# A second order for the same instructions on four engines of a fused two-layer kernel

## The chip, the cores and the metric

The kernel runs on the eight cores of one Trainium2 chip. Each core works on one sequence of 512 rows of 128 values, with its own copy of all weights; the cores exchange nothing. The metric is the device time in microseconds (us) of the slowest core. Inside a core five engines run their own programs in order and meet only at semaphores: TensorE (PE, products; PEld its weight loads), VectorE (DVE), ScalarE (ACT), GpSimd (POOL) and SyncE (SP, which only issues DMAs here).

## The reference

Each sequence `x` (512 x 128, float32) goes through four parts, each with a normalization before and after it and a residual around it:

```python
x = x + norm(linear_attention_stack(norm(x)))   # 6 layers, 8 heads of 16, hidden width 512
x = x + norm(spiking_mlp(norm(x)))              # relu^2, then 5 steps of a threshold unit
x = x + norm(state_space(norm(x)))              # in, long convolution by Fourier transforms, out
x = x + norm(gated_mix(norm(x)))                # sigmoid(r) * (relu(k)^2 @ Wv)
# a layer of the stack, on xn = norm(x)*w + b:
q, k, v = xn @ wq, xn @ wk, xn @ wv             # softmax of q along a head, of k along the sequence
x = (q @ (k.T @ v)) @ wo + bo + x
h = (norm(x)*w2 + b2) @ w1                      # 128 -> 512
x = leaky_relu(h) @ w2_ + x                     # 512 -> 128
```

The convolution's kernel is `k[d, t] = sum_n C*dB * exp(A*dt*t)`, 64 states for each of 128 channels.

## The kernel before, in words

All activations stay in SBUF as 128 channels x 512 positions, cut into two halves of 256 positions. The index `i` of most steps is `2*layer + half`, from 0 to 11; six layers give twelve items. The program of each engine is written out by hand as one long list of calls, and that list is the order of the engine; every call first waits for its semaphores and then issues its instructions. There is no scheduler at run time.

On TensorE a *wide* product has 256 columns and fp32 operands: `variance1` and `variance2` (mean of squares), `keys`, `attend`, four `hidden` and four `second` for each item. Steps with 128 columns are `queries`, `values`, `context`, `merge` and the transposes (`weights_turn`, `queries_turn`). *Narrow* products have 8 columns (`kernel_slice(0..63)`, which build the convolution's kernel while the stack runs) or 1 column (`hidden_bias_product(l, 0..3)`, which turn the offset of layer `l` into a bias). The narrow ones hang on little, so the lists place them where TensorE would else wait. `warm(n)` issues n products of zeros with 512 columns in bf16 into a bank that nobody reads then.

An attention phase runs like this: `residual2` of the layer before (DVE) gives `XS`; ACT squares it (`square1`), TensorE sums (`variance1`), ACT makes `RS` with a logarithm and an exponential (`root1`). DVE makes `KN` from `keys` and `XN` (`normal1`); POOL turns `XN` into `XA` (`affine`); from `XA` come queries and values. Softmax pieces go over DVE and ACT; POOL's `joint_least`, `joint_sum` (tiles `MIN`, `KSR`, `KST`) join the two halves, `queries_scale` makes `QN`. DVE's `gains` (`KRC`, `GAIN`), `merge_first` (`MA`) and `merge_second` (`MM`) end the phase; `attend` needs `MM`, `residual1` follows, then the wide products of `hidden` and `second` run densely. POOL also folds weights ahead of time (`fold_attention` makes `KF`, `fold_first` makes `W1F`, `centre` subtracts the column means from a layer's weights) and computes the sixteen arguments `exponents(c)` (tile `E2`), each of which ACT exponentiates in `powers(c)`; `kernel_slice(i)` needs `powers(i // 4)`.

After the stack comes the tail, a chain with less to fill it: `spiking_*`, `count`, `spectrum`, `transform`, `inverse`, `project_out`, then `tail_variance(SHIFT, h)`, `key`, `gate`, `value`, `gated_centre`, `tail_variance(GATED, h)` and `last_turn`, with `warm` calls in its gaps. SP's list of loads and stores has no part in the change.

In the trace all products of TensorE stand under the helper's line L251 (transposes L255), ACT's under L660 and L663; one fp32 product has two records.

Of the kernel before, what the change touches and what calls it, by code (L numbers as in the profile page):

```python
# [100 lines left out]
def build(nc, x, layers, bo, dp, bins_, early, ssm, tail, out):  # L101
    ctx = ExitStack()
    with ctx:
# [145 lines left out]
        def _(pe):  # L249
# [241 lines left out]
            start(); warm(1); input_turn(0); input_turn(1); warm(1); variance1(0); variance1(1)  # L491
            hidden_bias_product(0, 0); hidden_bias_product(0, 1); hidden_bias_product(0, 2); hidden_bias_product(0, 3)
            keys(0); keys(1); output_bias(0); queries(0); values(0); hidden_bias_product(1, 0); weights_turn(0)
            hidden_bias_product(1, 1); hidden_bias_product(1, 2); hidden_bias_product(1, 3); weights_turn(1)
            values(1); context(0); queries(1); context(1); queries_turn(0); merge(0); merge(1); output_bias(1)
            attend(0); input_centred_turn(0); input_centred_turn(1); hidden(0, 0); queries_turn(1); variance2(0)
            hidden(0, 2); warm(2); attend(1); hidden(0, 1); hidden(0, 3); hidden(1, 0); hidden(1, 1); variance2(1)
            second(0, 0); hidden(1, 2); hidden(1, 3); second(0, 1); second(0, 2); second(0, 3); second(1, 0)
            second(1, 1); second(1, 2); variance1(2); second(1, 3); keys(2); variance1(3); hidden_bias_product(2, 0)
            hidden_bias_product(2, 1); hidden_bias_product(2, 2); hidden_bias_product(2, 3); weights_turn(2); keys(3)  # L500
            values(2); queries(2); kernel_slice(0); kernel_slice(1); context(2); weights_turn(3); values(3)
            output_bias(2); queries(3); kernel_slice(2); context(3); merge(2); kernel_slice(3); queries_turn(2)
            merge(3); hidden_bias_product(3, 0); attend(2); hidden_bias_product(3, 1); hidden_bias_product(3, 2)
            hidden_bias_product(3, 3); hidden(2, 0); queries_turn(3); hidden(2, 1); variance2(2); attend(3)
            hidden(2, 2); hidden(2, 3); hidden(3, 0); hidden(3, 1); variance2(3); hidden(3, 2); hidden(3, 3)
            second(2, 0); second(2, 1); second(2, 2); second(2, 3); second(3, 0); second(3, 1); second(3, 2)
            second(3, 3); kernel_slice(4); variance1(4); keys(4); output_bias(3); variance1(5); kernel_slice(5)
            kernel_slice(6); keys(5); kernel_slice(7); kernel_slice(8); queries(4); values(4); weights_turn(4)
            queries(5); values(5); context(4); kernel_slice(9); kernel_slice(10); weights_turn(5); kernel_slice(11)
            hidden_bias_product(4, 0); kernel_slice(12); kernel_slice(13); context(5); merge(4)  # L510
            hidden_bias_product(4, 1); queries_turn(4); merge(5); hidden_bias_product(4, 2); queries_turn(5)
            kernel_slice(14); kernel_slice(15); attend(4); attend(5); kernel_slice(16); kernel_slice(17); hidden(4, 0)
            variance2(4); hidden(5, 0); hidden(4, 2); hidden(4, 1); variance2(5); hidden(4, 3); hidden(5, 1)
            hidden(5, 2); hidden(5, 3); second(4, 0); second(4, 1); second(4, 2); second(4, 3); second(5, 0)
            second(5, 1); second(5, 2); variance1(6); second(5, 3); keys(6); kernel_slice(18); kernel_slice(19)
            kernel_slice(20); hidden_bias_product(4, 3); variance1(7); keys(7); weights_turn(6); values(6); queries(6)
            kernel_slice(21); kernel_slice(22); context(6); queries(7); values(7); output_bias(4); weights_turn(7)
            kernel_slice(23); merge(6); kernel_slice(24); context(7); kernel_slice(25); kernel_slice(26)
            kernel_slice(27); merge(7); queries_turn(6); kernel_slice(28); kernel_slice(29); kernel_slice(30)
            attend(6); kernel_slice(31); kernel_slice(32); kernel_slice(33); queries_turn(7); hidden(6, 0)  # L520
            variance2(6); attend(7); hidden(6, 2); hidden(6, 1); hidden(6, 3); variance2(7); hidden(7, 2)
            hidden(7, 0); hidden(7, 1); hidden(7, 3); second(6, 0); second(6, 1); second(6, 2); second(6, 3)
            second(7, 0); second(7, 1); second(7, 2); variance1(8); second(7, 3); kernel_slice(34); kernel_slice(35)
            keys(8); hidden_bias_product(5, 0); hidden_bias_product(5, 1); variance1(9); kernel_slice(36); queries(8)
            keys(9); values(8); kernel_slice(37); hidden_bias_product(5, 2); kernel_slice(38); weights_turn(8)
            queries(9); values(9); context(8); weights_turn(9); kernel_slice(39); hidden_bias_product(5, 3)
            kernel_slice(40); context(9); merge(8); kernel_slice(41); queries_turn(8); merge(9); kernel_slice(42)
            kernel_slice(43); kernel_slice(44); kernel_slice(45); attend(8); output_bias(5); kernel_slice(46)
            kernel_slice(47); queries_turn(9); hidden(8, 0); hidden(8, 1); attend(9); variance2(8); hidden(8, 2)
            hidden(9, 0); variance2(9); hidden(8, 3); hidden(9, 2); hidden(9, 1); hidden(9, 3); second(8, 0)  # L530
            second(8, 1); second(8, 2); second(8, 3); second(9, 0); second(9, 1); second(9, 2); second(9, 3)
            variance1(10); keys(10); kernel_slice(48); kernel_slice(49); variance1(11); kernel_slice(50); keys(11)
            kernel_slice(51); kernel_slice(52); kernel_slice(53); queries(10); values(10); weights_turn(10)
            queries(11); kernel_slice(54); kernel_slice(55); values(11); weights_turn(11); kernel_slice(56)
            kernel_slice(57); kernel_slice(58); context(10); context(11); kernel_slice(59); kernel_slice(60)
            merge(10); merge(11); queries_turn(10); kernel_slice(61); kernel_slice(62); queries_turn(11); attend(10)
            kernel_slice(63); attend(11); hidden(10, 0); hidden(10, 1); hidden(10, 2); variance2(10); variance2(11)
# [3 lines left out]
            spiking_first(0, 2); spiking_first(0, 3); tail_variance(SPIKING, 0); spiking_first(1, 2)  # L541
            spiking_first(1, 0); spiking_first(1, 1); spiking_first(1, 3); tail_variance(SPIKING, 1)
            spiking_second(0, 0); spiking_second(0, 1); spiking_second(0, 2); spiking_second(0, 3)
            spiking_second(1, 0); spiking_second(1, 1); spiking_second(1, 2); spiking_second(1, 3); spectrum(2)
            count(0); spectrum(3); count(1); tail_variance(COUNT, 0); tail_variance(COUNT, 1); spectrum(4)
            spectrum(5); tail_variance(STATES_IN, 0); tail_variance(STATES_IN, 1); spectrum(6); project_in(0)
            project_in(1); spectrum(7); spectrum(8); output_offset(); transform(0); transform(1); inverse(2)
            inverse(0); inverse(3); inverse(1); warm(6); project_out(0); project_out(1); tail_variance(STATES_OUT, 0)
            tail_variance(STATES_OUT, 1); warm(7); tail_variance(SHIFT, 0); tail_variance(SHIFT, 1); key(0); gate(0)
            key(1); gate(1); value(0); value(1); gated_centre(0); gated_centre(1); tail_variance(GATED, 0)  # L550
            tail_variance(GATED, 1); warm(1); warm(1); warm(1); warm(4); warm(1); last_turn(0); last_turn(1)

        @block.gpsimd
        def _(pool):
# [89 lines left out]

            constants(); fold_attention(0); centre_offsets(); affine(0); centre(0); affine(1); joint_least(0)
            joint_sum(0); queries_scale(0); fold_first(0); centre(1); fold_attention(1); queries_scale(1); centre(2)
            centre(3); exponents(0); affine(2); affine(3); centre(4); joint_least(1); fold_attention(2); joint_sum(1)
            queries_scale(2); exponents(1); fold_first(1); queries_scale(3); fold_attention(3); exponents(2)
            exponents(3); exponents(4); fold_first(2); fold_first(3); fold_attention(4); exponents(5); centre(5)
            exponents(6); exponents(7); affine(4); affine(5); exponents(8); joint_least(2); joint_sum(2)  # L650
# [621 lines left out]
```

## Time and profile before

| | us |
|---|---|
| median of 3 runs | 198.13 |
| lowest and highest of them | 178.72, 198.64 |
| the profiled execution | 179.02 |
| its span on the slowest core (core 5) | 177.2 |
| spans of the eight cores | 174.6 to 177.2 |
| busy on core 5: PE, PEld, DVE, ACT, POOL | 164.0, 134.3, 107.6, 115.5, 53.7 |

The span runs from the first to the last instruction of a core; the 1.82 us between span and time lie outside it. Busy time of TensorE counts records whose ends are modelled, so it shows where TensorE waits, not how well it works. The granted clock is the share of 2.4 GHz that TensorE was given: 1.00 is that level, 0.50 is 1.2 GHz.

### The profile page before, as it was taken

Reading aid. Unit: us, or ns where it says so; the run is one execution under the profiler, and the core shown is the slowest. Engines: PE = TensorE matmul, PEld = TensorE weight load, DVE = VectorE, ACT = ScalarE, POOL = GpSimd, SP = SyncE. Lnnn points to the kernel's source line nnn. Section 1 sums busy time; section 2 is a strip of 40 time slices with the busy share of each in tenths; the row PEclk is TensorE's granted clock in tenths of the full one; section 3 lists DMA queues with packets and bytes.
Section 4 is the critical chain, followed back from the end, with each engine's and each line's share of the span. In section 5 each row is a group of like instructions: output and inputs, shape, how many; then the busy total and the mean of one; then the engine's idle time right before and its main releaser. Section 6 shows DMA issues by size and latency. Waiting matters only on the chain.

```text
span 177.2 us, 2917 instructions; the slowest of 8 cores (174.6 to 177.2 us)
## 1 busy us (share of the span) xinstructions
PE 164.0 (93%) x935; PEld 134.3 (76%) x935; DVE 107.6 (61%) x333; ACT 115.5 (65%) x317; POOL 53.7 (30%) x101
## 2 busy tenths in 40 slices
PE   7699998979999999999999999999999778986993
PEld 2279686968889988998898889978788568643751
DVE  0798968895558363745467255967567487634132
ACT  2467578837977887649878786569792930156572
POOL 2158805769957001549075003400000000000000
PEclk9999999999999999999999999999999999998799
DMA  4999996000000000000000000000000000000002
GB/s 118 264 321 313 360 353 229 7 2 0 4 0 0 4 2 0 0 0 6 0 0 0 4 0 0 0 2 4 2 0 0 0 0 4 0 0 0 0 0 59
DMA packets 2690, 9.10 MB, mean 51 GB/s; under 512 B 242, under 2 KB 1651, under 8 KB 2548
## 3 DMA queue, kind: packets, MB, share of 16 engines
q1 hardware_dynamic: 2530, 8.67, 15.5%
q10 hardware_dynamic: 146, 0.27, 0.5%
q8 instruction: 7, 0.11, 0.3%
q14 instruction: 7, 0.06, 0.1%
HBM read 8.67 MB, written 0.26 MB: 50 GB/s over the span
## 4 chain that ended last, share of the span: by engine, by line
PE 75%; DVE 12%; ACT 6%; DMA 3%; issue 2%; ACTq 0%; DVEq 0%
PE PS L251 72%; PE PS L255 3%; DMA XIN<-in_x 3%; ACT LV L660 2%; ACT RS L660 2%; ACT SQ L660 1%; ACT E L660 1%; DVE GAIN L972 1%; DVE XLN L907 1%; DVE CT L967 1%; DVE MM L983 1%; DVE MA L978 1%; DVE KN L1067 1%; ACT QE L660 0%; DVE IST L898 0%
## 5 line engine op out<-in xcount | busy, mean ns | idle before, releaser
L251 PE MATMUL PS<-SQ,MEAN 128*128 128x256 f32 x76 | 23.8, 399 | 2.7 <-ACT SQ L660 2.4
L251 PE MATMUL PS<-XS,W1F 128*128 128x256 f32 x96 | 24.1, 382 | 0.2 <-DVE XS L988 0.2
L251 PE MATMUL PS<-HL,LAYER 128*128 128x256 f32 x96 | 22.6, 380 | 0.0
L660 ACT ACTIVATE LV<-PS,EPSC 128x256 f32<-128x256 f32 x36 | 16.9, 470 | 5.6 <-PE PS L251 5.3
L251 PEld LDWEIGHTS PS<-HL,LAYER 128*128 128x128 f32 x96 | 17.7, 189 | 3.1 <-ACT HL L660 0.2
L251 PEld LDWEIGHTS PS<-XS,W1F 128*128 128x128 f32 x96 | 17.5, 190 | 3.1 <-issue 0.7
L251 PEld LDWEIGHTS PS<-SQ,MEAN 128*128 128x128 f32 x76 | 12.7, 189 | 7.9 <-ACT SQ L660 6.5
L251 PEld LDWEIGHTS PS<-CE,E 128*128 128x128 f32 x128 | 18.0, 191 | 0.7
L597 POOL TENSOR_SCALAR XA<-XN,LAYER 128x256 f32<-128x256 f32 x12 | 6.6, 551 | 35.4 <-DVE XN L940 35.4
L251 PE MATMUL PS<-CE,E 128*128 128x8 f32 x128 | 16.8, 236 | 0.0
L660 ACT ACTIVATE RS<-LV 128x256 f32<-128x256 f32 x38 | 15.8, 417 | 1.2
L586 POOL TENSOR_TENSOR E<-LA,CONST 128x512 f32<-128x512 f32 x16 | 16.4, 1039 | 0.0
L660 ACT ACTIVATE SQ<-XS 128x256 f32<-128x256 f32 x26 | 10.8, 414 | 8.3 <-DVE XS L988 5.7
L251 PE MATMUL PS<-LAYER,XA 128*128 128x128 f32 x96 | 14.1, 283 | 0.0
L251 PE MATMUL PS<-ZERO 128*128 128x512 bf16 x39 | 11.7, 449 | 1.2 <-DVE ZERO L893 1.2
L251 PEld LDWEIGHTS PS<-LAYER,XA 128*128 128x128 f32 x96 | 12.0, 191 | 0.8 <-POOL XA L597 0.4
L1000 DVE TENSOR_TENSOR XS<-PS,XS 128x256 f32<-128x256 f32 x12 | 5.1, 424 | 10.2 <-PE PS L251 10.1
L660 ACT ACTIVATE E<-E 128x512 f32<-128x512 f32 (+1 forms) x19 | 10.6, 586 | 0.1
L988 DVE TENSOR_TENSOR XS<-PS,XS 128x256 f32<-128x256 f32 x12 | 5.1, 423 | 8.2 <-PE PS L251 8.2
L995 DVE TENSOR_TENSOR QD<-PS,RS 128x256 f32<-128x256 f32 x12 | 5.1, 422 | 8.1 <-ACT RS L660 6.5
L663 ACT ACTIVATE QS<-PS 128x256 f32<-128x256 f32 x12 | 4.6, 384 | 7.9 <-PE PS L255 7.8
L251 PEld LDWEIGHTS PS<-ZERO 128*128 128x128 bf16 x39 | 4.2, 111 | 6.8 <-issue 3.1
(189 smaller groups left out, 352.3 us busy)
## 6 DMA issues: line engine op xcount, KB each, us to landing
LAYER<-in_layers SPq DMA_DIRECT2D x5, 770.0 KB, 13.1
LATE<-in_tail SPq DMA_DIRECT2D x1, 3137.5 KB, 23.6
LAYER<-in_layers SPq DMA_DIRECT2D x1, 576.0 KB, 7.8
XIN<-in_x SPq DMA_DIRECT2D x2, 128.0 KB, 4.6
CONST<-in_early ACTq DMA_DIRECT2D x1, 256.0 KB, 4.5
out<-QE SPq DMA_DIRECT2D x2, 128.0 KB, 1.9
LAYER<-in_layers SPq DMA_DIRECT2D x1, 194.0 KB, 4.5
STATE<-in_ssm SPq DMA_DIRECT2D x1, 128.0 KB
```

What stands on the lines that cost most here:

```text
L251: return nc.tensor.matmul(o, l, r, start=start, stop=stop, skip_group_check=True)
L255: last = nc.tensor.transpose(tile(o, j), tile(i, j), ID)
L586: tt(E2[:, c * SEQ:(c + 1) * SEQ].rearrange("p (i r) -> p i r", i=4), LA[:, 4 * c:4 * c + 4].unsqueeze(2).broadcast_to([P, 4, P]), IOTA.un ...
L597: ts(half(XA, h), half(XN, h), LAYER[l][:, LN:LN + 1], LAYER[l][:, LN + 1:LN + 2], ALU.mult, ALU.add).then_inc(s["xa"], 1)
L660: return nc.scalar.activation(o, i, f, **k)
L663: return nc.scalar.activation(o, i, ACT.Copy)
L907: last = ts(tile(XLN, j), tile(XIN, j), IMV[:, 2 * j:2 * j + 1], IRS[:, j:j + 1], ALU.subtract, ALU.mult)
L967: tt(CT[h][:, :], tile(A[h], 2), HMASK, ALU.mult).then_inc(s["ct"], 1)
L972: ts(GAIN[:, :], RAISE[:, :], KRC[:, 0:1], None, ALU.mult).then_inc(s["gain"], 1)
L988: tt(half(XS, h), left(B[h]), half(XS, h), ALU.add).then_inc(s["resid1"], 1)
L995: tt(half(HB[f], h), hidden_part(h, f), half(RS[1], h), ALU.mult).then_inc(s["hb"], 1)
L1000: tt(half(XS, h), left(A[h]), half(XS, h), ALU.add).then_inc(s["resid2"], 1)
```

## The change

The lists of calls on TensorE, POOL and ACT are written in another order, and DVE's in one place. No call is added or taken away, no wait is changed inside a call, and the number of `warm` products is the same, 39. Of the lists a line of TensorE's and one of DVE's show the kind of edit:

```diff
-            hidden(0, 2); warm(2); attend(1); hidden(0, 1); hidden(0, 3); hidden(1, 0); hidden(1, 1); variance2(1)
+            variance2(0); hidden(0, 2); attend(1); hidden(0, 3); hidden_bias_product(2, 0); hidden_bias_product(2, 1)
...
-            kernel_offset(); residual1(11); kernel_bands(0); kernel_bands(1); scaled(10, 0); scaled(10, 1)
+            residual1(11); kernel_offset(); kernel_bands(0); scaled(10, 0); scaled(10, 1); scaled(10, 2)
```

Narrow products between the end of one layer's `second` and the next layer's first `hidden`, counted in the two lists (layers 1 to 5): 12, 17, 17, 18, 16 before and 12, 16, 17, 18, 15 after. The other two now stand among the wide products of layer 0, in place of `warm(2)`, which moves to the start of the program.

First place: TensorE in the tail, from `tail_variance(STATES_OUT, h)` (first two rows) to the end. `PS7<-ZERO` are the `warm` products. Before:

```order
L251 MATMUL PS2<-SQ0,MEAN 128x256
L251 MATMUL PS5<-SQ0,MEAN 128x256
L251 MATMUL PS7<-ZERO 128x512 x7
L251 MATMUL PS0<-SQ1,MEAN 128x256
L251 MATMUL PS3<-SQ1,MEAN 128x256
...
L251 MATMUL PS7<-ZERO 128x512 x8
L255 MATMUL PS0<-CONST,QD 128x128 x2
L255 MATMUL PS3<-CONST,QD 128x128 x2
```

The same place after:

```order
L251 MATMUL PS2<-SQ0,MEAN 128x256
L251 MATMUL PS5<-SQ0,MEAN 128x256
L251 MATMUL PS7<-ZERO 128x512 x10
L251 MATMUL PS0<-SQ1,MEAN 128x256
L251 MATMUL PS3<-SQ1,MEAN 128x256
...
L251 MATMUL PS7<-ZERO 128x512 x4
L255 MATMUL PS0<-CONST,QD 128x128 x2
L255 MATMUL PS3<-CONST,QD 128x128 x2
L251 MATMUL PS7<-ZERO 128x512
```

Three of the eight `warm` products ahead of the last transposes now stand ahead of `tail_variance(SHIFT, 0)`, and one stands behind the last transpose.

Second place: TensorE at the start of layer 1's attention, from `keys(2)` (`XS,KF1`) on. `LAYER2 128x1` are `hidden_bias_product(2, f)`, `LAYER1,XA` values and queries, `CONST,EK` is `weights_turn`, `BO,EIGHTH` is `output_bias(2)`. Before:

```order
L251 MATMUL PS1<-XS,KF1 128x256
L251 MATMUL PS3<-SQ0,MEAN 128x256
L251 MATMUL PS6<-LAYER2 128x1 x4
L255 MATMUL PS1<-CONST,EK 128x128 x2
L251 MATMUL PS4<-XS,KF1 128x256
L251 MATMUL PS0<-LAYER1,XA 128x128 x2
```

After:

```order
L251 MATMUL PS1<-XS,KF1 128x256
L251 MATMUL PS6<-LAYER2 128x1 x2
L251 MATMUL PS3<-SQ0,MEAN 128x256
L251 MATMUL PS0<-LAYER1,XA 128x128 x2
L255 MATMUL PS1<-CONST,EK 128x128 x2
L251 MATMUL PS6<-BO,EIGHTH 128x128
L251 MATMUL PS4<-XS,KF1 128x256
```

Two narrow products moved ahead of the second variance, two left this place, and the second `keys` stands behind values and `output_bias`.

Third place: POOL in layer 1, from `centre(3)` on. `E2` are `exponents`, `XA` is `affine(2)` and `affine(3)`, `QN` is `queries_scale(2)` and `(3)`. Before:

```order
L580 TENSOR_TENSOR LAYER3<-LAYER3,WSUM 128x640
L586 TENSOR_TENSOR E2<-LA,CONST 128x512
L597 TENSOR_SCALAR XA<-XN,LAYER1 128x256 x2
...
L603 TENSOR_TENSOR QN<-QE,QRC 128x256
L586 TENSOR_TENSOR E2<-LA,CONST 128x512
L573 TENSOR_SCALAR W1F1<-LAYER1 128x512
L603 TENSOR_TENSOR QN<-QE,QRC 128x256
```

After (POOL's line numbers are one higher, as TensorE's list has one line more):

```order
L581 TENSOR_TENSOR LAYER3<-LAYER3,WSUM 128x640
L598 TENSOR_SCALAR XA<-XN,LAYER1 128x256
L587 TENSOR_TENSOR E2<-LA,CONST 128x512
L598 TENSOR_SCALAR XA<-XN,LAYER1 128x256
...
L604 TENSOR_TENSOR QN<-QE,QRC 128x256
L587 TENSOR_TENSOR E2<-LA,CONST 128x512 x2
L604 TENSOR_TENSOR QN<-QE,QRC 128x256
```

`exponents(0)` moved behind `affine(2)`, and `exponents(2)` took the place of `fold_first(1)` directly behind `exponents(1)`.

Elsewhere: POOL's `fold_attention(0)` (`KF0`) moves behind `centre_offsets` (tile `BO`); ACT's `bias_copy(0)` stands between the two `root1` of layer 0 and waits there for the fourth narrow product; `centre(6)` moves into layer 5; DVE's `kernel_offset` (waits for the finished convolution kernel) moves behind `residual1(11)`; ACT does `gate_exp(0)` ahead of `key_relu(0)`.

## Rows read from the trace of the kernel before

**Rows 1.** The page, part 4: shares of the chain that ended last.

```profile
PE 75%; DVE 12%; ACT 6%; DMA 3%; issue 2%; ACTq 0%; DVEq 0%
```

**Rows 2.** Span and mean granted TensorE clock of the cores.

```profile
core 0: 174.6 us, clock 1.000
...
core 3: 177.0 us, clock 0.988
core 4: 176.3 us, clock 0.990
core 5: 177.2 us, clock 0.988
core 6: 176.3 us, clock 0.988
core 7: 175.9 us, clock 1.000
```

**Rows 3.** Busy time in stretches, core 5: stretch, length, engines, PEclk, DMA, GB/s.

```profile
29.30:40.50 11.20, 9.62 (x71) 8.25 (x69) 9.63 (x29) 6.95 (x22) 8.47 (x14) 1.00 0.05 18
40.50:113.70 73.20, 73.20 (x462) 65.94 (x462) 41.49 (x133) 57.12 (x153) 31.91 (x57) 1.00 0.00 1
```

**Rows 4.** The same view of core 5 in the tail.

```profile
158.20:162.60 4.40, 3.09 (x12) 1.18 (x10) 2.15 (x5) 3.64 (x10) 0.00 (x0) 1.00 0.00 0
162.60:166.30 3.70, 3.65 (x9) 2.98 (x10) 0.85 (x2) 0.75 (x3) 0.00 (x0) 0.54 0.00 0
```

**Rows 5.** The same view of core 4, behind layer 1's attention.

```profile
39.80:43.30 3.50, 3.50 (x11) 2.74 (x11) 0.07 (x1) 1.60 (x5) 3.50 (x5) 0.51 0.00 0
```

**Rows 6.** Timeline of PE, core 5, tail: start, length, instruction, count, idle before.

```profile
160.38 0.70 PE L251 MATMUL PS<-SQ,MEAN 128*128 128x256 f32 x2 [0.49 <-ACT SQ L660]
...
162.65 5.38 PE L251 MATMUL PS<-XP,LAYER 128*128 128x256 f32 x16 [0.71 <-DVE XP L1144]
...
171.66 1.89 PE L251 MATMUL PS<-ZERO 128*128 128x512 bf16 x8
```

**Rows 7.** Timeline of PE, core 7, the same products.

```profile
162.70 3.69 PE L251 MATMUL PS<-XP,LAYER 128*128 128x256 f32 x16 [0.71 <-DVE XP L1144]
```

**Rows 8.** Timeline of core 5, start of the program, DVE and POOL.

```profile
8.75 2.16 DVE L913 TENSOR_SCALAR XCT<-XIN,IMV 128x128 f32<-128x128 f32 x4
8.78 1.46 POOL L641 TENSOR_TENSOR BO<-BO,BSUM 1x768 f32<-1x768 f32 x1
```

**Rows 9.** Timeline of core 5, layer 1's attention phase, all engines.

```profile
30.40 1.03 POOL L586 TENSOR_TENSOR E<-LA,CONST 128x512 f32<-128x512 f32 x1
30.50 0.70 PE L251 MATMUL PS<-SQ,MEAN 128*128 128x256 f32 x2 [0.53 <-ACT SQ L660]
...
30.75 0.97 DVE L940 TENSOR_TENSOR XN<-XS,RS 128x256 f32<-128x256 f32 x1
...
31.04 0.95 PE L251 MATMUL PS<-LAYER 128*128 128x1 f32 x8
...
32.43 0.41 DVE L940 TENSOR_TENSOR XN<-XS,RS 128x256 f32<-128x256 f32 x1
...
35.33 0.37 POOL L569 TENSOR_SCALAR KF<-LAYER 128x128 f32<-128x128 f32 x1
...
36.30 0.62 POOL L603 TENSOR_TENSOR QN<-QE,QRC 128x256 f32<-128x256 f32 x1
...
36.85 1.08 DVE L972 TENSOR_SCALAR GAIN<-RAISE,KRC 128x2 f32<-128x2 f32 x1
36.87 1.04 POOL L586 TENSOR_TENSOR E<-LA,CONST 128x512 f32<-128x512 f32 x1
...
39.18 0.70 PE L251 MATMUL PS<-QS,MM 128*128 128x256 f32 x2 [0.40 <-DVE MM L983]
```

**Rows 10.** The chain in order of time, core 5: start, length, what.

```profile
16.79 0.23 DVE GAIN L972
...
168.06 0.39 ACT E L660
```

More of the change, by code:

```diff
@@ L488, in last_turn @@
                 transposes(left(A[h]), half(XF, h)).then_inc(s["xf_T"], 1)
[L491 to L494, printed above, removed]
@@ L500, in _ @@
[L500 to L504, printed above, removed]
@@ L505, in _ @@
[L505 to L514, printed above, removed]
@@ L520, in _ @@
[L520 to L529, printed above, removed]
@@ L530, in _ @@
[L530 to L534, printed above, removed]
@@ L535, in _ @@
-            kernel_slice(57); kernel_slice(58); context(10); context(11); kernel_slice(59); kernel_slice(60)
-            merge(10); merge(11); queries_turn(10); kernel_slice(61); kernel_slice(62); queries_turn(11); attend(10)
-            kernel_slice(63); attend(11); hidden(10, 0); hidden(10, 1); hidden(10, 2); variance2(10); variance2(11)
+            start(); warm(1); input_turn(0); warm(1); input_turn(1); variance1(0); warm(2); hidden_bias_product(0, 0)
+            variance1(1); keys(0); hidden_bias_product(0, 1); hidden_bias_product(0, 2); hidden_bias_product(0, 3)
@@ new lines, in _ @@
+            output_bias(0); keys(1); queries(0); values(0); weights_turn(0); hidden_bias_product(1, 0)
+            hidden_bias_product(1, 1); hidden_bias_product(1, 2); weights_turn(1); hidden_bias_product(1, 3)
+            values(1); context(0); queries(1); context(1); merge(0); output_bias(1); queries_turn(0); merge(1)
+            input_centred_turn(0); input_centred_turn(1); attend(0); hidden(0, 0); hidden(0, 1); queries_turn(1)
+            variance2(0); hidden(0, 2); attend(1); hidden(0, 3); hidden_bias_product(2, 0); hidden_bias_product(2, 1)
@@ new lines, in _ @@
+            hidden(1, 0); hidden(1, 1); variance2(1); hidden(1, 2); second(0, 0); second(0, 1); hidden(1, 3)
+            second(0, 2); second(0, 3); second(1, 0); second(1, 1); second(1, 2); variance1(2); second(1, 3); keys(2)
+            hidden_bias_product(2, 2); hidden_bias_product(2, 3); variance1(3); values(2); weights_turn(2)
+            output_bias(2); keys(3); queries(2); context(2); kernel_slice(0); values(3); kernel_slice(1)
+            hidden_bias_product(3, 0); weights_turn(3); queries(3); context(3); merge(2); kernel_slice(2)
@@ new lines, in _ @@
+            queries_turn(2); merge(3); hidden_bias_product(3, 1); hidden_bias_product(3, 2); hidden_bias_product(3, 3)
+            attend(2); kernel_slice(3); kernel_slice(4); kernel_slice(5); hidden(2, 0); queries_turn(3); hidden(2, 1)
+            variance2(2); attend(3); hidden(2, 2); hidden(2, 3); hidden(3, 0); variance2(3); hidden(3, 2)
+            hidden(3, 1); hidden(3, 3); second(2, 0); second(2, 1); second(2, 2); second(2, 3); second(3, 0)
+            second(3, 1); second(3, 2); second(3, 3); output_bias(3); variance1(4); keys(4); keys(5); variance1(5)
@@ new lines, in _ @@
+            hidden(4, 1); variance2(4); hidden(4, 2); variance2(5); hidden(5, 0); hidden(5, 2); hidden(4, 3)
+            hidden(5, 1); hidden(5, 3); second(4, 0); second(4, 1); second(4, 2); second(4, 3); second(5, 0)
+            second(5, 1); second(5, 2); variance1(6); second(5, 3); keys(6); kernel_slice(18); kernel_slice(19)
+            keys(7); variance1(7); kernel_slice(20); kernel_slice(21); weights_turn(6); values(6); queries(6)
+            kernel_slice(22); kernel_slice(23); context(6); queries(7); values(7); kernel_slice(24); weights_turn(7)
@@ new lines, in _ @@
+            second(7, 0); second(7, 1); second(7, 2); variance1(8); second(7, 3); keys(8); kernel_slice(35)
+            kernel_slice(36); kernel_slice(37); kernel_slice(38); variance1(9); hidden_bias_product(5, 0); queries(8)
+            keys(9); values(8); hidden_bias_product(5, 1); weights_turn(8); hidden_bias_product(5, 2)
+            hidden_bias_product(5, 3); values(9); queries(9); context(8); weights_turn(9); kernel_slice(39)
+            kernel_slice(40); kernel_slice(41); context(9); kernel_slice(42); merge(8); kernel_slice(43); merge(9)
@@ new lines, in _ @@
+            queries_turn(8); kernel_slice(44); kernel_slice(45); output_bias(5); attend(8); kernel_slice(46)
+            kernel_slice(47); kernel_slice(48); queries_turn(9); hidden(8, 0); hidden(8, 1); attend(9); hidden(8, 2)
+            variance2(8); hidden(9, 0); variance2(9); hidden(8, 3); hidden(9, 1); hidden(9, 2); hidden(9, 3)
+            second(8, 0); second(8, 1); second(8, 2); second(8, 3); second(9, 0); second(9, 1); second(9, 2)
+            second(9, 3); variance1(10); keys(10); kernel_slice(49); kernel_slice(50); variance1(11); keys(11)
@@ L642, in centre_offsets @@
                    ALU.subtract).then_inc(s["bo_c"], 1)
[L645 to L648, printed above, removed]
@@ L649, in _ @@
-            exponents(3); exponents(4); fold_first(2); fold_first(3); fold_attention(4); exponents(5); centre(5)
-            exponents(6); exponents(7); affine(4); affine(5); exponents(8); joint_least(2); joint_sum(2)
+            constants(); centre_offsets(); fold_attention(0); affine(0); centre(0); affine(1); joint_least(0)
+            fold_attention(1); joint_sum(0); queries_scale(0); centre(1); fold_first(0); fold_first(1)
+            queries_scale(1); centre(2); centre(3); affine(2); exponents(0); affine(3); centre(4); joint_least(1)
@@ L651, in _ @@
+            joint_sum(1); queries_scale(2); exponents(1); exponents(2); queries_scale(3); exponents(3); exponents(4)
+            exponents(5); exponents(6); fold_attention(2); exponents(7); exponents(8); fold_first(2); fold_first(3)
+            centre(5); affine(4); affine(5); fold_attention(3); joint_least(2); fold_first(4); joint_sum(2)
             queries_scale(4); queries_scale(5); affine(6); affine(7); joint_least(3); joint_sum(3); exponents(9)
-            queries_scale(6); queries_scale(7); exponents(10); exponents(11); fold_attention(5); exponents(12)
@@ L653, in _ @@
-            exponents(13); mixed_weights(); affine(8); exponents(14); affine(9); exponents(15); joint_least(4)
-            joint_sum(4); queries_scale(8); fold_first(4); queries_scale(9); centre(6); affine(10); affine(11)
-            fold_first(5); joint_least(5); joint_sum(5); queries_scale(10); queries_scale(11)
+            queries_scale(6); queries_scale(7); exponents(10); fold_attention(4); exponents(11); exponents(12)
+            exponents(13); exponents(14); fold_attention(5); exponents(15); mixed_weights(); affine(8); affine(9)
@@ L657, in _ @@
+            joint_least(4); joint_sum(4); queries_scale(8); queries_scale(9); affine(10); affine(11); joint_least(5)
+            fold_first(5); joint_sum(5); centre(6); queries_scale(10); queries_scale(11)
         @block.scalar
```

114 lines of the change are left out of this document (61 added, 53 removed).

## The prediction

> **What bounds the kernel now.** The chain that ended last says who: PE holds 75% of it, DVE 12%, ACT 6% [rows 1]. The spans by core come next, since the slowest one is the time. They run from 174.6 to 177.2 us, and the reader should see which cores are long: 3, 4, 5 and 6 have a mean granted clock of 0.988 to 0.990, core 7 has 1.000 and 175.9, core 0 1.000 and 174.6 [rows 2]. So part of the slowest span is a short stretch at the lower level of the clock. The windows find it. On core 5 the stretch 162.60 to 166.30 has PEclk 0.54 [rows 4], and the sixteen `key` and `gate` records in it take 5.38 us [rows 6]; on core 7, at the full level, they take 3.69 [rows 7]: 1.69 us. The stretch just before, 158.20 to 162.60, has PE busy for 3.09 of 4.40 [rows 4], with gaps of 0.49 ahead of the SHIFT variance and 0.71 ahead of `key` [rows 6]. On core 4 the clock fell elsewhere, behind the attention of layer 1 (0.51 in 39.80 to 43.30) [rows 5].
>
> The windows of core 5 then tell where there is anything to gain. From 40.50 to 113.70 PE has a record in flight for 73.20 of 73.20 us, over 462 instructions [rows 3]. There a product that is moved only takes the place of another; nothing is waited for that the narrow products don't already fill. Before it, in the attention of layer 1 (29.30 to 40.50), PE is busy for 9.62 of 11.20: 1.58 us of waits [rows 3]. The timeline names the largest: 0.53 ahead of `variance1(3)`, waiting for its square, while eight narrow records (0.95) stand behind it; and 0.40 ahead of `attend(2)`, waiting for `MM` [rows 9]. Ahead of `MM` on DVE stands a `GAIN` of 1.08 us, and POOL's `exponents(1)` runs for 1.04 from 0.02 us later [rows 9]; in layer 0 the same `GAIN` took 0.23 [rows 10]. `XN(2)` shows the same: 0.97 with `exponents(0)` beside it, 0.41 without [rows 9].
>
> **The change, part by part.** All sums are made against the profiled execution, 179.02 us: span 177.2 and 1.82 outside it, which no edit touches. It lies beside the lowest of the three runs shown (178.72); their median is 198.13, which I do not forecast from. Instructions are the same in number, so only waits, collisions and the clock can change.
>
> *Tail, clock.* Three `warm` products more ahead of the SHIFT variance. One takes 1.89/8 = 0.24 [rows 6], three 0.71. The 0.49 us gap is filled and up to 0.71 - 0.49 = 0.22 runs over. PE is then busy up to that variance, and I take it that the clock holds on cores 3, 5 and 6, since core 7 shows the same program without a fall. The slowest core is then one like core 7: 175.9 - 177.2 = **-1.3**. Ends: 0 (one late core still falls) and -1.3; overrun included below.
>
> *Layer 1, attention.* Two narrow products (half of the eight records of 0.95, so 0.48) go ahead of `variance1(3)` into its 0.53 of waiting; the other two (0.48) leave the phase. `affine(2)` ahead of `exponents(0)` frees `XN(2)`: 0.97 - 0.41 = 0.56 earlier, but `XN(3)` now lies beside `exponents(0)`. Against it, `bias_copy(2)` stands ahead of `square1(3)` on ACT; behind it waits all that `variance1(3)` feeds. No row has it waiting for its last product there; the nearest is the wait of 0.53 that it must share. And the second `keys` is later by the products now ahead of it. The pair `exponents(1)` behind `queries_scale(2)` is unchanged, so I keep `GAIN` at 1.08. Ends: -1.6 (all waits gone) and +1.0 (`GAIN` blocked for a second `exponents`, 1.04). I take **-0.45**: the 0.48 that leave the phase count, and the rest cancels, about.
>
> *Start.* `KF0` now stands behind `BO`. In before, DVE's four `XCT` took 2.16 beside 1.46 of `BO` [rows 8]; they would overlap a longer stretch of POOL by one `KF`, 0.37 [rows 9]. Behind `XCT` are `XN(0)` and all of layer 0. `bias_copy(0)` between the two `root1` adds a copy and a wait for the fourth narrow product. Ends 0 and +0.4; I take **+0.15**.
>
> *Layers 2 to 5.* Most narrow products only change place within phases that are filled anyway; layers 2 and 5 have one each less, the two that layer 0 takes. In the filled stretch two products at 0.95/4 = 0.24 are 0.48 less on PE [rows 9]; in layer 0 they replace two `warm`, 0.48, so nothing is given back there. But the chain of DVE and ACT through a phase is as long as before, so half or more of it comes back as waiting. I take **-0.2** (ends -0.5 and 0). `kernel_offset` behind `residual1(11)` costs nothing while the wide products of item 10 cover it; without them it would hold up `scaled(10, 0)`.
>
> *Tail, the rest.* `gate_exp(0)` ahead of `key_relu(0)` puts one ACTIVATE of 0.39 [rows 10] ahead of the copy that `value` needs: +0.2, as half of it is covered by the `gate` product. Four `warm` fewer ahead of the last transposes: 0.95 us of PE that only wait for `last_turn`'s input, -0.1. `count` ahead of `spectrum(2)`: -0.1, one narrow gap less. Sum **0** (ends -0.3 and +0.4).
>
> Sum: -1.3 - 0.45 + 0.15 - 0.2 + 0 = -1.8, so 179.02 - 1.8 = **177.2 us**.
>
> One rule speaks against this change. The rows show a two-sided collision: `GAIN`, with two values per partition, took 1.08 beside POOL's `exponents` against 0.23 alone [rows 9, 10]. The Trainium skill, "SBUF — State Buffer", section "Who interferes with whom", says that VectorE and GpSimd share one pair of ports as an exclusive lock and that the one to issue first keeps it for its whole instruction while the other blocks. By the rows the new pair `exponents(1)`, `exponents(2)` costs nothing more, as `GAIN` started 0.02 us ahead and ended with the first; by the rule a `GAIN` issued in the first one's time could also find the second in its way, and the sum would be 177.2 + 1.0 = 178.2.
>
> **The rivals.**
>
> *A late core still loses its clock.* The gap of 0.71 ahead of `key` remains [rows 6], and core 4 fell in layer 1 [rows 5], where the waits are only rearranged. One core is enough, as the slowest counts. The fall costs 1.69 less what the start differs: core 4 at 176.3 and core 6 at 176.3 are less long than core 5 [rows 2]. Time: 177.2 + 1.5 = 178.7. For it: four of eight cores fell. Against: the largest gap is filled. Chance 0.25.
>
> *All waits go.* The new order takes all 1.58 us of layer 1 instead of 0.45, the whole 0.5 of layers 2 to 5 instead of 0.2, and in the tail the 0.71 ahead of `key` (the 0.49 ahead of SHIFT is counted with the clock). 177.2 - 1.13 - 0.3 - 0.71 = 175.1. For it: the order was rewritten in every layer, so waits too short for one product may vanish together. Against: the full stretch has no idle time to give [rows 3]. Chance 0.16.
>
> *Slower: `GAIN` stuck behind two `exponents`.* POOL does `exponents(1)` and `exponents(2)` in one go behind `queries_scale(2)`, 2.08 us. It decides if `GAIN` comes to the ports after `exponents(1)` has begun and does not get in between: in before it was 0.02 us ahead [rows 9]. Then `GAIN` ends 1.04 later, `MA`, `MM` and `attend(2)` with it, and with no narrow products left over to fill that time PE waits: the -0.45 turns into +1.0, and a wait of that length before the wide products can bring core 4's fall to the late cores, 1.69 more [rows 5]. That is 177.2 + 1.45 = 178.65 with no fall and 178.65 + 1.69 = 180.3 with one; I give it 180.3, past the 179.02 of before. For it: 0.02 us is little. Against: what feeds `GAIN` (`joint_sum`) is now 0.37 earlier, as `fold_attention(2)` no longer stands ahead of it [rows 9]. Chance 0.09.
>
> **How the numbers follow.** Forecast 0.5, with 176.4 to 177.9 as its own range (the ends of its terms, taken together by halves); late core 0.25; all waits 0.16; slower 0.09. The time given is the forecast's, 177.2. The range from 174.9 to 179.3 holds the forecast, the late core, and most of the all-waits case; it leaves out most of the slower one. A measurement of this kernel tells about 2% from no change, 3.6 us here: faster than 175.4 is most of the all-waits case and a little else (0.13), slower than 182.6 only the end of the last (0.03), the rest, 0.84, within.
>
> **What would show it.** Right: no core with a mean clock under 0.995; `key` and `gate` at 3.69 on every core; the SHIFT variance without a gap ahead; layer 1 from `keys(2)` to the first `hidden(2, 0)` some 0.45 shorter, `XN(2)` at 0.41 and `variance1(3)` with no wait; the filled stretch still full. Wrong: a core with 0.988; `GAIN` above 1.1 in layer 1 and a wait ahead of `attend(2)` longer than 0.40; a new wait ahead of `variance1(1)` at the start by `bias_copy(0)`; layers 2 to 5 shorter by more than 0.5, which would mean that full is not the same as bound.

## The result, and the profile after

Ratio of the changed kernel to the one before: **1.0113**, 95% interval 1.0066 to 1.0159: about 2 us slower. The forecast was 177.2 us, 1.0% faster, with a range up to 179.3. The profiled execution took 180.27 us. Executions in the slow state are left out of every ratio and of the table's counts: in some a pair of cores or a whole die ran at a lower clock, in others one core alone had lost the clock for longer than usual (a mean clock of 0.961 to 0.972 on one core in 9 of all 93 executions of the kernel before, in none of the 81 that count), so long falls of single cores are counted too low.

The cores of the changed kernel, to be read against [rows 2]:

```profile
core 0: 177.9 us, clock 0.989
core 1: 175.1 us, clock 0.999
core 2: 178.5 us, clock 0.981
core 3: 177.1 us, clock 0.989
core 4: 176.7 us, clock 0.990
core 5: 176.9 us, clock 0.990
core 6: 174.2 us, clock 0.997
core 7: 175.7 us, clock 1.000
```

The cores at the full clock are as short as before. Five of eight have lost clock, and core 2, with 0.981, more than any core in [rows 2]. The chain that ended last differs little from [rows 1]:

```profile
PE 72%; DVE 10%; ACT 9%; DMA 4%; issue 2%; SPq 1%; POOL 0%; ACTq 0%; DVEq 0%; POOLq 0%
```

The windows say where the clock fell. Columns as in [rows 3]; core 0, then core 2, then core 4, each the stretch ahead of the fall and the stretch of it:

```profile
30.70:34.10 3.40, 2.44 (x16) 1.67 (x14) 2.41 (x8) 2.50 (x8) 2.14 (x3) 1.00 0.03 10
34.10:37.60 3.50, 3.50 (x15) 3.32 (x16) 2.12 (x8) 2.09 (x6) 2.26 (x4) 0.51 0.00 0
```

```profile
93.30:96.70 3.40, 3.40 (x29) 3.20 (x28) 2.90 (x10) 2.71 (x8) 0.96 (x3) 1.00 0.00 0
96.70:103.60 6.90, 6.90 (x21) 5.83 (x22) 0.87 (x3) 1.32 (x5) 0.62 (x1) 0.51 0.00 0
```

```profile
75.20:78.60 3.40, 3.40 (x27) 3.05 (x26) 2.00 (x6) 1.46 (x4) 1.16 (x3) 1.00 0.00 0
78.60:82.00 3.40, 3.40 (x10) 2.77 (x9) 0.42 (x1) 1.76 (x6) 3.40 (x5) 0.50 0.00 0
```

On core 0 (and core 3) it fell in layer 1's attention, after a stretch with PE busy 2.44 of 3.40. On core 4 (and core 5) it fell at the end of layer 3's attention and on core 2 at the end of layer 4's, there for twice as long. In both of these PE had a record in flight for the whole stretch ahead: these are parts of the full stretch of [rows 3]. The same stretch of core 7, without a fall, is full too (72.93 of 72.98):

```profile
41.02:114.00 72.98, 72.93 (x457) 66.09 (x458) 41.10 (x133) 55.66 (x150) 31.59 (x57) 1.00 0.00 1
```

The tail did what the prediction said. On core 7 the ten `warm` products take 2.32 us and the SHIFT variance follows with no gap (0.49 in [rows 6]); `key` and `gate` take 3.69:

```profile
158.41 2.32 PE L251 MATMUL PS<-ZERO 128*128 128x512 bf16 x10
160.57 0.70 PE L251 MATMUL PS<-SQ,MEAN 128*128 128x256 f32 x2
...
162.84 3.69 PE L251 MATMUL PS<-XP,LAYER 128*128 128x256 f32 x16 [0.71 <-DVE XP L1145]
```

At the start, ACT's second logarithm in layer 0 (`root1(1)`) begins 2.1 to 2.65 us behind the first on the eight cores, right after the copy that `bias_copy(0)` makes. Core 7 of the changed kernel:

```profile
9.65 0.46 ACT L661 ACTIVATE LV<-PS,EPSC 128x256 f32<-128x256 f32 x1
...
12.23 0.17 ACT L664 ACTIVATE CB<-PS 128x4 f32<-128x4 f32 x1 [1.68 <-PE PS L251]
12.30 0.47 ACT L661 ACTIVATE LV<-PS,EPSC 128x256 f32<-128x256 f32 x1
```

In the kernel before it begins 0.88 us behind; core 5 of the run `b_again` below:

```profile
9.31 0.46 ACT L660 ACTIVATE LV<-PS,EPSC 128x256 f32<-128x256 f32 x1
...
10.19 0.47 ACT L660 ACTIVATE LV<-PS,EPSC 128x256 f32<-128x256 f32 x1
...
11.02 0.15 ACT L663 ACTIVATE CB<-PS 128x4 f32<-128x4 f32 x1
```

Layer 1's `GAIN`, the place of the slower rival, was not held up on the six cores whose clock had not yet fallen there: 0.31 us on core 7, ahead of both `exponents` (1.08 in [rows 9]):

```profile
38.06 0.31 DVE L973 TENSOR_SCALAR GAIN<-RAISE,KRC 128x2 f32<-128x2 f32 x1
38.30 2.04 POOL L587 TENSOR_TENSOR E<-LA,CONST 128x512 f32<-128x512 f32 x2
```

On cores 0 and 3, which had just fallen, it began 0.05 us ahead of the two `exponents` and took 1.12 and 1.11, so it ended with the first of them.

From `keys(2)` to the first `hidden(2, 0)` layer 1's attention takes 10.70 us without a fall (11.12 before). These are core 7 of the kernel before and core 7 of the changed one, and the two products of the latter that [rows 9] showed waiting:

```profile
29.43:40.55 11.12, 9.54 (x69) 8.18 (x68) 9.61 (x28) 6.86 (x22) 8.39 (x14) 1.00 0.07 25
```

```profile
30.31:41.02 10.71, 9.59 (x70) 8.40 (x68) 8.46 (x29) 7.81 (x23) 8.28 (x13) 1.00 0.01 5
```

```profile
31.82 0.70 PE L251 MATMUL PS<-SQ,MEAN 128*128 128x256 f32 x2 [0.57 <-ACT SQ L661]
...
39.71 0.70 PE L251 MATMUL PS<-QS,MM 128*128 128x256 f32 x2
```

TensorE is busy as long as before (9.59 against 9.54) and waits 0.46 us less. The wait ahead of `variance1(3)` is still there (0.57), the one ahead of `attend(2)` is gone. On cores 0 and 3 of the changed kernel, which fell in this phase, it takes 13.07 us. That is 2.4 more, while a fall elsewhere cost about 1.7; the longer `GAIN` may be the rest.

### The profile page after: what moved, and what is told of

Its sections match the earlier page's. It is cut to its first block, busy times and chain, and to the rows that moved or that the text cites. A ratio compares the mean times of both kernels' runs of the same rounds, so it can differ in the third digit from the quotient of the medians.

```text
span 178.5 us, 2917 instructions; the slowest of 8 cores (174.2 to 178.5 us)
## 1 busy us (share of the span) xinstructions
PE 165.5 (93%) x935; PEld 136.5 (76%) x935; DVE 106.6 (60%) x333; ACT 115.3 (65%) x317; POOL 53.6 (30%) x101
## 4 chain that ended last, share of the span: by engine, by line
PE 72%; DVE 10%; ACT 9%; DMA 4%; issue 2%; SPq 1%; POOL 0%; ACTq 0%; DVEq 0%; POOLq 0%
PE PS L251 68%; DMA LAYER<-in_layers 4%; PE PS L255 4%; ACT LV L661 2%; ACT RS L661 2%; ACT E L661 2%; ACT SQ L661 1%; DVE KN L934 1%; DVE KN L1070 1%; ACT QE L661 1%; DVE KN L1068 1%; SPq L234 0%; DVE QD L1073 0%; DVE VS L1073 0%; DVE E L1120 0%
## 5 line engine op out<-in xcount | busy, mean ns | idle before, releaser
L251 PE MATMUL PS<-XS,W1F 128*128 128x256 f32 x96 | 26.2, 401 | 0.6 <-DVE XS L989 0.6
L251 PEld LDWEIGHTS PS<-XS,W1F 128*128 128x128 f32 x96 | 18.6, 202 | 4.0 <-POOL W1F L574 1.0
L251 PEld LDWEIGHTS PS<-SQ,MEAN 128*128 128x128 f32 x76 | 13.2, 193 | 6.5 <-ACT SQ L661 4.9
L251 PEld LDWEIGHTS PS<-LAYER,XA 128*128 128x128 f32 x96 | 12.3, 191 | 1.3 <-POOL XA L598 1.0
L251 PE MATMUL PS<-ZERO 128*128 128x512 bf16 x39 | 11.2, 430 | 1.2 <-DVE ZERO L894 1.2
L941 DVE TENSOR_TENSOR XN<-XS,RS 128x256 f32<-128x256 f32 x12 | 5.9, 496 | 6.5 <-ACT RS L661 6.3
```

What stands on the lines that cost most here:

```text
L251: return nc.tensor.matmul(o, l, r, start=start, stop=stop, skip_group_check=True)
L941: tt(half(XN, h), half(XS, h), half(RS[0], h), ALU.mult).then_inc(s["xn"], 1)
```

## The experiments

A *fall* is a stretch at half clock. Theory 1: the changed kernel waits no longer than the one before, but its cores lose clock more often, by stretches in layers 0, 1, 3 and 4. Its rivals are that the falls are as frequent before and the waits are longer, or that one part alone carries it. To tell them apart the lists were cut, on all engines, behind layer 1 and behind layer 5's `hidden`, and parts of either kernel put together. Each execution gives the mean clock of eight cores, so falls can be counted without a trace: one of 3.4 us at half clock takes 0.5 x 3.4 / 176 = 0.0097 off the mean, so 0.99 is one, 0.98 two (or one twice as long), 0.97 three (or one of 10.2 us). Cores at 0.994 and above count as none: in the traces such cores lost the clock only at the end, where no product is left, as core 5 of `l1_tail_fill` (0.995):

```profile
173.70:175.30 1.60, 0.00 (x0) 0.00 (x0) 0.00 (x0) 0.00 (x0) 0.00 (x0) 0.50 0.29 84
```

The table holds all of it; a longer fall counts as two or three. The last column gives the starts of the falls in the one trace of each run, over its eight cores; traces marked * are of executions outside the counts.

| run | ratio (95%) | falls per core | cores with two or more | median span without a fall | falls begin at (us) |
|---|---|---|---|---|---|
| `b_again` | 0.9992 (0.9976 to 1.0009) | 35/96 | 0 | 175.1 | 40.4, 40.8 |
| after | 1.0113 (1.0066 to 1.0159) | 49/56 | 13 | 175.2 | 33.3, 34.1, 78.6, 78.9, 96.7 |
| `front_only` | 1.0199 (1.0177 to 1.022) | 29/40 | 5 | 175.6 | 12.1, 32.8, 33.7, 34.0, 34.5 |
| `middle_only` | 1.0126 (1.0079 to 1.0174) | 27/32 | 6 | 175.3 | 39.9, 40.0, 40.1, 78.3, 79.1, 164.4 |
| `tail_only` | 0.9992 (0.9971 to 1.0014) | 31/80 | 0 | 175.1 | seven from 39.8 to 41.4 |
| `start_only` | 1.013 (1.006 to 1.0199) | 18/24 | 3 | 176.4 | 12.3, 13.0, 41.7, 43.7, 46.5 * |
| `start_act` | 1.0008 (0.9993 to 1.0023) | 33/72 | 0 | 175.5 | 40.4, 40.8, 41.1, 162.4, 162.6 |
| `layer1_only` | 0.9991 (0.9969 to 1.0013) | 22/96 | 0 | 174.7 | 161.8, 162.2, 163.1 |
| `layer1_tail` | 0.9992 (0.9961 to 1.0023) | 15/72 | 0 | 174.6 | 33.8 |
| `layer3_pe` | 1.016 (1.0097 to 1.0223) | 13/16 | 2 | 176.8 | 9.3, 40.5, 166.3 (cores 0 to 5) * |
| `tail_fill` | 0.9909 (0.9874 to 0.9944) | 0/48 | 0 | 175.0 | 13.1 * |
| `l1_tail_fill` | 0.9897 (0.9868 to 0.9927) | 0/40 | 0 | 174.95 | none |
| `mid_fill` | 1.0008 (0.9977 to 1.004) | 15/56 | 4 | 175.1 | 77.2, 78.7, 96.4 |
| `mid_fill2` | 0.9997 (0.9966 to 1.0028) | 8/64 | 0 | 175.8 | none |
| `after_act` | 1.0058 (1.0031 to 1.0085) | 52/80 | 17 | 174.6 | 33.5, 78.1, 96.0 |

**The kernel before, again.**

> The kernel before, unchanged, to have its cores' clocks in many executions. Theory 1 (the changed kernel loses its time to falls of TensorE's clock that are more frequent and stand in the attention phases instead of the tail): spans without a fall (clock 1.000) of 174.6 to 175.9 us as in the first trace, at most 0.6 falls per core, rarely two on one core. Rival (the falls are as frequent before, the waits are longer after): 0.8 or more falls per core here too.

Measured: 35 falls in 96 core executions, never two on one core. The executions of the kernel before that stood beside all runs say the same more sharply: in the 81 that count the worst core had one fall, never none and never two. So 179 us is the time of a core with one fall. In the changed kernel every execution that counts had a core with two or three. Its spans by falls are 175.2, 177.1, 178.7 and 180.3 us (none to three; 23, 20, 10 and 3 cores), and 178.7 to 180.3 with the 1.8 us outside the span is the measured time. The spans without a fall, 175.1 and 175.2, are equal: net of what its parts add and save in waits, the loss is clock.

**Three parts, each alone in the kernel before.**

> The kernel before with the lists of the changed kernel up to the end of layer 1 (all four engines), layers 2 to 5 and the tail as before. Theory 1: a little of the loss, ratio 1.000 to 1.006, from the 1.4 us that layer 0 lost and the 0.95 that layer 1 gave back in the two traces, with a fall behind layer 1's attention on one or two cores. Rival (the front carries the loss): ratio 1.008 to 1.013, the middle alone nothing.

> The kernel before with the lists of the changed kernel for layers 2 to 5 only. Theory 1: ratio 1.004 to 1.010, falls near 78 and 97 us (layers 3 and 4) on two or more cores, where the kernel before showed none, and those of the tail stay. Rival (the front carries the loss): 0.997 to 1.002, no falls in layers 3 and 4.

> The kernel before with the lists of the changed kernel behind layer 5 only (three warm products more ahead of the SHIFT variance, count ahead of a spectrum product, gate_exp first). By the step of the prediction on the tail: no core falls near 162 us, 0.5 to 1.3 us faster, ratio 0.993 to 0.998. Rival (the tail's falls do not hang on that gap): ratio 0.999 to 1.002 with falls at 162 to 166 us still on two or more cores.

The front costs more than the whole change, the middle as much, and they don't add up, which fits a time set by the worst core alone. The expectation put the front's loss far too low and the middle's somewhat (1.0126 against at most 1.010). On core 7 of `front_only` the clock stayed down for 10.2 us in layer 0, which no trace of the kernel before shows:

```profile
5.00:12.10 7.10, 5.33 (x28) 3.19 (x26) 6.65 (x20) 3.46 (x11) 2.81 (x5) 1.00 0.90 265
12.10:22.30 10.20, 9.94 (x44) 9.25 (x43) 5.44 (x17) 4.43 (x16) 5.97 (x13) 0.50 1.02 341
```

The middle brings falls at 78 to 79 us, as expected, and none at 97. The tail alone gains nothing, yet not for the reason that its rival gave: its trace has no fall at 162 us, but seven cores fell at 40 us, at the same price. Over all traces of executions that count, falls between 160 and 168 us stand on 9 of 48 cores with the old tail and on 0 of 56 with the new one. `tail_only` has the whole new order behind layer 5; that the three `warm` products alone close the place was not tried.

**Which part of the front.**

> The kernel before with the changed lists of all engines from the start to the end of layer 0's wide products only (the two hidden_bias_product of layer 2 stay in layer 1). Theory 1a (the new start leaves TensorE thinly used in layer 0, and the clock falls there): as in front_only, one core with a fall of about 10 us near 12 us and a span near 180, ratio 1.015 to 1.02. Rival (the start only costs about 0.5 us of waits): ratio 1.001 to 1.005 and never more than one fall on a core.

> The kernel before with the changed lists of layer 1 only (with the two narrow products of it that go into layer 0 in place of warm(2), centred_copy ahead of square2(0), and kernel_slice(4) and (5) taken from layer 2). By the prediction's step: 0.45 to 0.95 us less waiting; theory 1: spans without a fall near 174.3, ratio 0.994 to 0.999, the fall at 40 us gone or moved to 33 us, at most one per core. Rival (layer 1's new order brings the second and third fall): ratio 1.005 or more, two falls on some core.

The start brings a core with three falls or one of 10.2 us, and 1.3 us of waits (176.4 against 175.1, from three executions). Layer 1 in the new order saves 0.4 us of waits and brings no second fall, and still the time is that of before: in each execution some core had its one fall.

**The pair in the start.** In `start_only` two calls went back:

```diff
-            root1(0); bias_copy(0); root1(1); output_bias_copy(0); ...
+            root1(0); root1(1); bias_copy(0); output_bias_copy(0); ...
...
-            output_bias(0); keys(1); queries(0); ...
+            keys(1); output_bias(0); queries(0); ...
```

> start_only with one pair of calls put back: bias_copy(0) behind root1(1) on ACT, and output_bias(0), which waits for it, behind keys(1) on TensorE. In the trace of start_only the logarithm of root1(1) starts 1.2 us later than in the kernel before (inputs aligned), right behind the copy, which waits for the narrow products that now stand behind keys(0). Theory 2 (this wait is the loss of the start): spans without a fall 175.1 to 175.6 instead of 176.4, no long fall near 12 us, ratio 0.998 to 1.004. Rival (KF0 behind BO is the loss, 0.4 to 0.5 us, and the narrow products ahead of variance1(1)): spans without a fall 176.0 to 176.4 and the ratio 1.01.

The long falls become rare: none in the nine executions that count, and with all executions taken a core between 0.95 and 0.972 in 1 of 13, against 6 of 7 in `start_only` and 9 of 93 of the kernel before. The waits fall by 0.9 us, and the ratio from 1.013 to 1.0008. The second logarithm begins 1.17 us behind the first on core 3:

```profile
9.46 0.46 ACT L660 ACTIVATE LV<-PS,EPSC 128x256 f32<-128x256 f32 x1
...
10.63 0.48 ACT L660 ACTIVATE LV<-PS,EPSC 128x256 f32<-128x256 f32 x1 [0.26 <-PE PS L251]
11.13 0.42 ACT L660 ACTIVATE RS<-LV 128x256 f32<-128x256 f32 x1
11.62 0.17 ACT L663 ACTIVATE CB<-PS 128x4 f32<-128x4 f32 x1
```

The 0.4 us that are left (175.5 against 175.1) were not split between `KF0` behind `BO` and the narrow product ahead of `variance1(1)`. The same pair put back in the changed kernel:

> The changed kernel with the one pair of calls put back: bias_copy(0) behind root1(1) on ACT, output_bias(0) behind keys(1) on TensorE. Theory 2 (this pair brings the long fall near 12 us and some 0.9 us of waiting; layers 2 to 5 bring the rest): 0.4 to 0.6 falls per core instead of 0.9, no fall in layer 0, spans without a fall near 174.6, ratio to the kernel before 1.000 to 1.006. Rival (the changed kernel's falls all come from layers 1 to 5, the start's pair costs it nothing): ratio 1.008 to 1.013.

1.0058 instead of 1.0113: by these values the pair carries about half of the loss, though the two intervals overlap. Part of it is waiting (spans without a fall 174.6 instead of 175.2), part the cores with three falls (3 of 56, here 0 of 80). Falls did not go as low as expected (0.65 per core); those in layers 1, 3 and 4 remain, as in its trace.

**Layers 2 to 5.** First a try with TensorE's list of layer 3 alone, which taught little: in the two executions that count even the spans without a fall grew by 1.7 us, and why was not looked into. Its trace has no fall near 78 us.

> The kernel before with TensorE's order of layer 3 alone as in the changed kernel (keys(7) and variance1(7) ahead of two narrow products instead of behind all four, a narrow product ahead of them less and more behind them). Theory 1b (a longer run of narrow and 128-column products without a wide one lets the clock fall): falls at 78 to 79 us, two falls on some core, ratio 1.005 to 1.010. Rival (the falls at 78 us come from ACT's and POOL's order in layer 3 or from layer 2): no fall there, ratio 0.998 to 1.002.

Then `tail_fill`, in which layer 1's waits hold products of zeros (below), with the changed middle, and the same with such products in layers 3 and 4:

> tail_fill with the changed lists of layers 2 to 5: the start and layer 1 as before with the filled waits, the tail as changed, so that only layers 2 to 5 can bring a fall. Theory 1 (layers 2 to 5 in the new order bring falls of their own near 78 and 97 us, at 1.7 us each): 0.2 to 0.5 falls per core, 176.8 to 178.5 for the slowest span, ratio to the kernel before 0.996 to 1.004. Rival (the falls of layers 2 to 5 come only after one in layer 1): falls on less than one core in ten, ratio 0.988 to 0.993.

> mid_fill with eight more products of zeros (256 columns, bf16): two each ahead of kernel_slice(25) and (27) in layer 3 and of kernel_slice(42) and (44) in layer 4. Theory 1b (the falls near 78 and 97 us follow a run of narrow and 128-column products that keeps TensorE busy but does little): no falls at 78 and 97, spans without a fall up to 0.9 us longer by the products themselves, so 0.99 to 0.997 for the ratio. Rival (what falls there is not set by what TensorE does in those stretches): falls as in mid_fill, ratio 0.005 above it.

With the old start, the filled layer 1 and the new tail, the middle's falls stand alone at 77 to 79 and 96 us in the trace, and they take back the gain of `tail_fill` (1.0008 against 0.9909). On core 0 of `mid_fill` the clock stayed down for 6.8 us after a stretch with no idle time:

```profile
73.80:77.20 3.40, 3.40 (x28) 3.05 (x26) 2.52 (x10) 1.76 (x5) 1.46 (x2) 1.00 0.00 0
77.20:84.00 6.80, 6.80 (x21) 5.72 (x22) 1.76 (x5) 2.45 (x7) 6.51 (x9) 0.50 0.01 2
```

Eight products of zeros in those two phases cost 0.7 us without a fall (175.8) and left no core with two falls in 64 instead of 4 in 56, and 8 falls instead of 15. The ratios can't be told apart (0.9997 and 1.0008), and where the eight falls stand is not known, as the one trace has none; that the products keep the clock up in these layers is not shown. Which call in layers 3 and 4 lets it fall stays open.

**Closing the falls.** `tail_only` with twelve products in waits of layer 1:

```diff
+            def fill(times):
+                pe.wait_ge(s["bm_out"], 3)
+                for _ in range(times):
+                    mm(right(pPREP), ZERO[:, 0:P], ZERO[:, 0:HALF])
...
-            merge(3); hidden_bias_product(3, 0); attend(2); hidden_bias_product(3, 1); hidden_bias_product(3, 2)
-            hidden_bias_product(3, 3); hidden(2, 0); ...
+            fill(6); merge(3); hidden_bias_product(3, 0); fill(4); attend(2); hidden_bias_product(3, 1)
+            hidden_bias_product(3, 2); fill(2); hidden_bias_product(3, 3); hidden(2, 0); ...
```

> tail_only, with twelve more products of zeros (256 columns, bf16, into the half of a bank that nobody reads then) in the waits of layer 1's attention: six ahead of merge(3), four ahead of attend(2), two ahead of hidden_bias_product(3, 3). Theory 1 (falls at 40 us come from the waits there, those at 162 us from the gap in the tail, and only with both closed does the slowest core lose its one fall): falls on at most one core in ten, slowest span 176 to 176.5, ratio 0.988 to 0.993. Rival (the prediction's tail step alone was enough, or the falls do not hang on these waits): ratio 0.998 to 1.003.

No fall on 48 cores and 0.9909, faster than both kernels, with the same span without a fall (175.0 against 175.1): the products cost nothing there. This is the gain that the prediction had put down to the tail alone. The stretch ahead of the place and the place itself, first core 4 of `tail_only`, then core 5 of `tail_fill`:

```profile
37.10:40.50 3.40, 2.42 (x15) 2.13 (x16) 2.98 (x9) 1.42 (x4) 1.99 (x5) 1.00 0.00 0
40.50:43.90 3.40, 3.40 (x11) 2.77 (x10) 0.26 (x1) 1.73 (x5) 3.40 (x4) 0.50 0.00 0
```

```profile
36.40:39.80 3.40, 3.40 (x30) 2.80 (x29) 3.22 (x9) 0.80 (x2) 1.99 (x3) 1.00 0.02 5
39.80:43.30 3.50, 3.50 (x20) 3.00 (x20) 1.42 (x4) 2.88 (x7) 3.50 (x5) 1.00 0.00 0
```

A third place stays open: the trace of `tail_fill` has a fall of 6.8 us from 13.1 us on core 2, in layer 0, although its start is the old one. With the new tail, layer 1 in its new order was tried too, first without and then with products in its waits:

> layer1_only with the changed lists of the tail as well: the two steps for which the prediction forecast a gain, without the changed start and without layers 2 to 5. Spans without a fall had a median of 174.7 us in layer1_only against 175.1 in the kernel before, and its one trace has falls at 162 us alone, which the three warm products should close. Theory 1: falls on less than one core in ten, ratio 0.984 to 0.992. Rival (a fall still comes somewhere on one of eight cores): ratio 0.996 to 1.001.

> layer1_tail with eleven more products of zeros (256 columns, bf16) in layer 1: five ahead of hidden_bias_product(2, 2), four ahead of values(2), two ahead of hidden_bias_product(3, 3). If its one fall near 34 us comes from the waits there, as the fall at 40 us did in the old order: falls on less than one core in ten, spans without a fall near 174.7, ratio 0.984 to 0.990, below the 0.9909 of tail_fill. If the products themselves delay the phase: spans without a fall at 175.1 or above, ratio 0.990 to 0.995.

`layer1_tail` stayed at 0.9992, since one core in five still fell (at 33.8 us in its trace). `l1_tail_fill` went to 0.9897, not to be told from `tail_fill`; its products cost 0.3 us without a fall (174.95 against 174.6). Its cores:

```profile
core 0: 174.8 us, clock 0.998
core 1: 174.5 us, clock 1.000
...
core 4: 176.1 us, clock 1.000
core 5: 175.3 us, clock 0.995
...
core 7: 175.8 us, clock 0.997
```

## Why the prediction was wrong

*Tail, clock (-1.3).* With the new tail the clock held there (0 of 56 cores against 9 of 48), but the term did not reach the time. The step that failed is "The slowest core is then one like core 7". It was read from one execution, in which four cores fell, and the one of them that fell in layer 1 was left to a rival. The kernel before falls at two places in its traces, 40 and 162 us, and at least one core of eight fell in each of the 81 executions that count. Closing the tail's place alone gives nothing (0.9992); closing both gives 0.009 (1.6 us). Closing the one in layer 1 alone was not tried.

*Start (+0.15, at most +0.4).* Mis-sized: 1.3 us of waits, 0.9 of them by the pair around `bias_copy(0)` (0.6 in the changed kernel). The prediction counted a copy and a wait for the fourth narrow product, but not that this product now stood behind `keys(0)`, and that TensorE's own `output_bias(0)` waits for the copy, with `keys(1)` behind it. That the clock falls there far more often than before, for up to 10.2 us, was in no term.

*Layer 1 (-0.45).* Right in size (-0.4 without falls), but by luck, and worth nothing in the time, for the same reason as the tail. The sum counted 0.48 of narrow products that leave the phase; two `kernel_slice` come in for them (12 narrow products in both lists), and TensorE's busy time is the same. The wait ahead of `variance1(3)` was not filled (0.57), and `GAIN`, kept at 1.08 in the sum, took 0.31. What the phase gained is mainly the 0.40 ahead of `attend(2)`.

*Layers 2 to 5 (-0.2).* No gain came: without a fall 175.3 in `middle_only` against 175.1, and 175.1 in `mid_fill` against 175.0 in `tail_fill`. The step that failed is the first reading: that in the full stretch "a product that is moved only takes the place of another". For waits that is nearly so. For the clock the order counted: with all four lists of the middle changed, falls came at 78 and 96 us, where no trace of the old order that is read here has one.

*Tail, the rest (0).* Held as a sum (175.1 in `tail_only`); its three parts were not taken apart.

*The rivals.* A core that keeps losing its clock was the right one, but it was priced as one fall on one core (178.7 us, where the ratio makes 181.0). Two and three on one core were not thought of. `GAIN` behind two `exponents` did not happen: it came 0.24 us ahead of them, and where it came only 0.05 ahead, on the two cores that had fallen, it ended with the first. All waits did not go.

## What to carry to other kernels

In this kernel the time was that of the core that lost its clock most, so on eight cores count falls per core over many executions (the mean clock of each core is enough) before any term is summed from one trace. A gain in waits below the price of a fall, here 1.7 us or more, showed only when the places where the clock falls in most executions were closed; products of zeros in waits that exist anyway closed one here at no cost. When calls are moved ahead of each other, follow the waits of both engines round the loop: a copy that moved up on one engine held up the product that the other engine needed first.

## What the runs showed of the hardware

The clock fell after stretches in which TensorE had no idle time at all in the profile's busy view (3.40 of 3.40, three times above). From 75.20 to 78.60 core 7 of the changed kernel and core 4 of the kernel before were as full (3.40 of 3.40) and kept 1.00 behind it: busy time does not tell whether the clock will hold. The Trainium skill, "TensorE: Matmul & The Clock Gate", section "Why this matters for your kernels", advises to avoid long idle gaps between bursts of products. No long gap stood ahead of the falls in layer 1 and the tail (0.71 us at most), and none at all ahead of those at 78 and 96 us, so keeping that advice was not enough here.

A fall can also last: 6.8 us in layers 0, 3 and 4 and 10.2 us in layer 0, against 3.4 for all others that began while products ran. A fall of 3.4 us cost about 1.7, and 2.4 in layer 1's new order. The same program fell on different cores and at different places from one execution to the next.
